# Step 0 of a two-layer graph attention kernel: first keys by feature chunks instead of token halves

## The chip, the cores and the metric

The program runs on all 8 cores of one Trainium2 chip, each core with an eighth of the batch: 16 graphs, as 4 quads of 4 graphs, each quad through two layers. No core talks to another. The metric is device microseconds of the slowest core. PE is TensorE, DVE is VectorE, ACT is ScalarE, POOL is GpSimd, SP is SyncE, whose queue issues most DMAs. "SPq" and "ACTq" in a row are the instructions that issue a DMA.

## The reference

Two layers of the same form run over x of shape (128 graphs, 128 nodes, 512 features); layer 1 has no output projection.

```python
q = (x @ Wq + bq).reshape(b, n, H, HD)          # H = 8 heads of HD = 64
k = (x @ Wk + bk).reshape(b, n, H, HD)
v = (x @ Wv + bv).reshape(b, n, H, HD)
scores = einsum('bqhd,bkhd->bhqk', q, k) / sqrt(HD) + (1 - adj) * -1e9
attn = softmax(scores, axis=-1)
out = einsum('bhqk,bkhd->bqhd', attn, v).reshape(b, n, d)
x = layernorm(x + out @ Wo + bo)                # layer 1: layernorm(x + out)
```

## The kernel before

All projections are done in three products: each float32 operand is split into a high part (rounded to the type that TensorE takes) and a low part (the rest), and hi·hi + hi·lo + lo·hi is summed in PSUM. ACT or DVE makes the high part by a copy, DVE or POOL makes the low part by a subtraction.

A step works on one quad, 512 tokens. x of a quad lies in SBUF with features on the partitions, as 4 chunks of 128 features by 512 tokens (`xt_hi`, `xt_lo`). Keys and queries are each 4 tiles of 128 output features by 512 tokens; a tile is one PSUM bank and 12 matmuls (4 chunks of the contraction, 3 products), and its bank is emptied by ACT (`keys_out`, `queries_out`). After keys and queries come the values of graph 0, the scores, the attention of the quad before, the other values, and in layer 0 the output projection. Each engine runs its own list of instructions, written out by hand, with semaphores between them; no scheduler moves anything. PE's list is `step(s)` for s = 0 to 6 and then `last_step()`.

Step 0 is special, as nothing is in SBUF yet. PE first runs 30 matmuls on a zeroed tile into bank 0 (L720). The loads that the first keys need are 8 of 256 KB: the four graphs of the first quad (`x_raw0` to `x_raw3`, each all 512 features of 128 tokens), and Wk as 4 groups of 128 columns (`k_in[u]`: columns of output tile u, all 4 contraction chunks). Wk's first group is issued from ACT's queue, the rest from SP's, which holds some of them back until an earlier one has landed. The halves of Wq follow on SP's queue, then the small tables, Wv, the next quad's x, Wo.

PE then does keys tile 0 and tile 1 in halves of 256 tokens, in the order (tile 0, graphs 0 and 1), (tile 1, graphs 0 and 1), (tile 0, graphs 2 and 3), (tile 1, graphs 2 and 3): that is `first_unit`, L493. Tiles 2 and 3, and the four query tiles, are the ordinary `feature_unit`, L515. The high parts of graphs 0 and 2 are made by DVE, those of 1 and 3 by ACT; the low parts by POOL and DVE.

Of the kernel before, what the change touches and what calls it, by code (L numbers as in the profile page):

```python
# [21 lines left out]
F32 = mybir.dt.float32  # L22
# [25 lines left out]
def adj_resnorm_kernel(nc, x_tok, x_feat, adj, wts, biases, out):  # L48
# [3 lines left out]
    with ExitStack() as ctx:  # L52
# [96 lines left out]
        x_hi_act = sem("x_hi_act")  # L149
        x_hi_set = sem("x_hi_set")  # L150
        x_lo_first = sem("x_lo_first")
# [44 lines left out]
        X_BEFORE = -2  # L196
# [14 lines left out]
        def columns(t, u):  # L211
            return t[:, :, P * u:P * (u + 1)]

        def key_landing(u):
            return landing[u // 2][:, u % 2 * NC * P:(u % 2 + 1) * NC * P].rearrange("p (c n) -> p c n", c=NC)
# [80 lines left out]
        def load_key_columns(eng, u):  # L296
            eng.dma_start(key_landing(u), columns(wts["k0"].rearrange("(c p) n -> p c n", p=P), u)).then_inc(k_in[u], 16)
# [21 lines left out]
        def _(sp):  # L319
# [4 lines left out]
            def load_first_x(b):  # L324
                sp.dma_start(x_raw[b][:], x_feat[0, b]).then_inc(raw_in[b], 16)
# [6 lines left out]
            def load_raw(s, b, layer):  # L332
# [8 lines left out]
                if s > 1:  # L341
                    sp.wait_ge(x_lo_set, X_BEFORE + QB * (s - 1) + b + 1)
                elif b % 2 == 0:
                    sp.wait_ge(x_lo_set, b // 2 + 1)
                else:
                    sp.wait_ge(x_lo_first, b // 2 + 1)
                sp.dma_start(raw_of(b)[:], src).then_inc(raw_in[b], 16)

            def load_res(a, b):
                if a == LAST:  # L350

                    sp.wait_ge(x_lo_set, X_BEFORE + QB * (LAST + 1))
# [104 lines left out]
            sp.wait_ge(raw_in[3], 16)  # L457
            for tile, n in ((bk_col[0], "bk0"), (bq_col[0], "bq0")):
                sp.dma_start(tile[:], biases[n + "_col"]).then_inc(cols_in, 16)
            sp.wait_ge(k_in[3], 16)  # L460
# [24 lines left out]
        def _(pe):  # L485
            def first_unit(u, m):

                tok = slice(m * T // 2, (m + 1) * T // 2)
                cols = slice(u * P, u * P + P)

                def product(wp, xp, first, last):
                    for c in range(NC):
                        end = pe.matmul(ring[K_BANK[u]][:, tok], wp[:, c, cols], xp[:, c, tok],  # L493
                                        start=(first and c == 0), stop=(last and c == NC - 1))
                    return end

                pe.wait_ge(x_hi_set, m + 1)
                pe.wait_ge(x_hi_act, m + 1)
                pe.wait_ge(k_hi_set, u + 1)
                product(w_hi["k"], xt_hi[0], True, False)  # L500
                pe.wait_ge(x_lo_set, m + 1)
                pe.wait_ge(x_lo_first, m + 1)
                product(w_hi["k"], xt_lo[0], False, False)
                pe.wait_ge(k_lo_set, u + 1)
                end = product(w_lo["k"], xt_hi[0], False, True)
                if m == 1:
                    end.then_inc(k_done, 1)


# [91 lines left out]
            def step(s):  # L601
# [4 lines left out]
                if not first:  # L606
                    pe.wait_ge(x_hi_set, X_BEFORE + QB * s + QB)
                    pe.wait_ge(x_lo_set, X_BEFORE + QB * s + QB)
# [3 lines left out]
                for m in range(NC):  # L612

                    if m == 0:
                        need(pe, masked_set, 2 * QB * s)
                    else:
                        need(pe, v_set, QB * a + m + 1)
# [674 lines left out]
```

## Time and profile before

| | us |
|---|---|
| median of 3 runs (range) | 390.27 (389.39 to 410.61) |
| the profiled execution | 389.89 |
| its span on the slowest core, core 6 | 387.7 |
| spans of the 8 cores | 385.0 to 387.7 |
| first key matmul, core 6 | 7.40 |
| first query matmul, core 6 | 20.93 |

The span runs from the first to the last instruction of a core; the profiled execution's time is 2.2 us longer than it. The profile is of core 6. A matmul's duration in a row includes the end of its pipeline, which overlaps the next one: the pace of a stream is the distance between starts.

### The profile page before, as it was taken

How to read it: one execution, taken by the hardware profiler on the slowest of the kernel's cores; microseconds unless marked ns; L12 is line 12 of the kernel's file. 1: busy time of each engine (PE TensorE's matmuls, PEld its weight loads, DVE VectorE, ACT ScalarE, POOL GpSimd, SP SyncE). 2: the span in 40 equal slices, each digit the busy share in tenths (PEclk: the TensorE clock that was granted, in tenths of full speed). 3: DMA queues.
4: the chain of work that ended last, by engine and by line, in shares of the span. 5: the costliest groups of instructions: out<-in, count | busy, mean ns of one | idle time of the engine just before them, and what ended most of it. 6: DMA issues, size and time to landing. Idle time of an engine off the chain costs nothing.

```text
span 387.7 us, 7589 instructions; the slowest of 8 cores (385.0 to 387.7 us)
## 1 busy us (share of the span) xinstructions
PE 378.9 (98%) x2498; PEld 321.2 (83%) x2498; DVE 253.3 (65%) x936; ACT 213.6 (55%) x699; POOL 175.5 (45%) x173
## 2 busy tenths in 40 slices
PE   8899999999999999999999999999999999999994
PEld 7788888888888888889888898888888888888784
DVE  2663931586932869608589867792399529749975
ACT  2655963594233971428964269233495339538642
POOL 1131458045755429626208627664057404513662
PEclk9999999999999999999999999999999999999999
DMA  6899954613567044679342675356617771674784
GB/s 157 244 294 241 213 167 109 167 31 80 138 188 219 3 108 101 159 188 310 82 141 68 167 187 170 87 151 164 207 42 168 212 233 27 148 188 150 182 228 169
DMA packets 55191, 60.94 MB, mean 157 GB/s; under 512 B 6464, under 2 KB 39488, under 8 KB 55104
## 3 DMA queue, kind: packets, MB, share of 16 engines
q1 hardware_dynamic: 51168, 58.62, 56.9%
q10 hardware_dynamic: 3984, 1.84, 2.0%
q8 instruction: 20, 0.33, 0.4%
q14 instruction: 19, 0.16, 0.2%
HBM read 27.93 MB, written 15.73 MB: 113 GB/s over the span
## 4 chain that ended last, share of the span: by engine, by line
PE 87%; DMA 4%; DVE 3%; POOL 2%; issue 2%; ACTq 1%; ACT 0%; POOLq 0%
PE ring L515 44%; PE ring L524 30%; PE ring L551 8%; PE ring L562 6%; POOL prob L1162 2%; DMA x_raw<-x_feat 1%; DMA prob<-w_k 1%; DMA att_lo<-bv_row 1%; ACTq L311 1%; DVE norm L991 1%; PE ring L493 1%; DVE prob L925 1%; DVE x_raw L985 1%; DVE xt_lo L890 0%; POOL x_res L1182 0%
## 5 line engine op out<-in xcount | busy, mean ns | idle before, releaser
L1162 POOL TENSOR_TENSOR prob<-prob,inv_sum 128x512 f32<-128x512 f32 x64 | 66.9, 1071 | 103.3 <-DVE inv_sum L933 103.3
L925 DVE CUSTOM_DVE_ANT_0 prob<-ring,mask 128x128 f32<-128x128 f32 x256 | 55.3, 285 | 82.5 <-PE ring L551 82.5
L770 ACT ACTIVATE prob<-prob,neg_max 128x128 f32<-128x128 f32 x256 | 99.3, 405 | 11.6 <-DVE neg_max L925 11.6
L750 ACT ACTIVATE k_full<-ring,bk_col 128x512 f32<-128x512 f32 x32 | 37.3, 1220 | 61.6 <-PE ring L515 61.6
L1152 POOL TENSOR_TENSOR xt_lo<-x_raw,xt_hi 128x512 fp32r<-128x512 f32 x30 | 41.7, 1410 | 27.8 <-DVE xt_hi L903 27.8
L770 ACT ACTIVATION_READ_ACCUMULATOR prob<-prob,neg_max 128x1 f32 x256 | 52.4, 205 | 0.0
L756 ACT ACTIVATE q_full<-ring,bq_col 128x512 f32<-128x512 f32 x32 | 22.0, 689 | 54.4 <-PE ring L515 54.4
L515 PE MATMUL ring<-xt_lo,w_hi_q 128*128 128x512 f32 x128 | 49.8, 389 | 0.0
L515 PE MATMUL ring<-xt_hi,w_hi_q 128*128 128x512 f32 x128 | 49.8, 389 | 0.0
L515 PE MATMUL ring<-xt_hi,w_lo_q 128*128 128x512 f32 x128 | 49.8, 389 | 0.0
L524 PE MATMUL ring<-w_hi_v,xt_hi 128*128 128x512 f32 x124 | 49.4, 398 | 0.0
L524 PE MATMUL ring<-w_hi_v,xt_lo 128*128 128x512 f32 x124 | 48.3, 390 | 0.0
L524 PE MATMUL ring<-w_lo_v,xt_hi 128*128 128x512 f32 x124 | 48.3, 390 | 0.0
L515 PE MATMUL ring<-xt_hi,w_hi_k 128*128 128x512 f32 x120 | 46.8, 390 | 0.0
L515 PE MATMUL ring<-xt_lo,w_hi_k 128*128 128x512 f32 x120 | 46.7, 389 | 0.0
L515 PE MATMUL ring<-xt_hi,w_lo_k 128*128 128x512 f32 x120 | 46.7, 389 | 0.0
L1170 POOL TENSOR_TENSOR norm<-norm,minus_half 128x1 f32<-128x1 f32 x32 | 18.6, 582 | 47.7 <-DVE norm L997 44.7
L903 DVE CAST xt_hi<-x_raw 128x512 fp32r<-128x512 f32 x30 | 25.6, 892 | 9.4 <-DMA x_raw<-x_feat 9.4
L551 PEld LDWEIGHTS ring<-k_full,q_full 64*128 64x128 f32 x512 | 29.2, 188 | 2.8 <-issue 2.8
L551 PE MATMUL ring<-k_full,q_full 64*128 64x128 f32 x512 | 30.7, 275 | 0.0
L1157 POOL TENSOR_TENSOR x_res<-x_res,bo_row 128x512 f32<-128x512 f32 x16 | 20.1, 1284 | 21.5 <-DMA x_res<-x_tok 21.5
L524 PEld LDWEIGHTS ring<-w_hi_v,xt_hi 128*128 128x128 f32 x124 | 23.3, 188 | 5.9 <-issue 1.2
(94 smaller groups left out, 696.6 us busy)
## 6 DMA issues: line engine op xcount, KB each, us to landing
x_raw<-x_feat SPq DMA_DIRECT2D x32, 256.0 KB, 6.1
prob_t<-prob SPq DMA_DIRECT2D x64, 128.0 KB, 2.7
prob_t<-prob_t SPq DMA_DIRECT2D x60, 128.0 KB, 2.7
x_res<-x_tok SPq DMA_DIRECT2D x28, 256.0 KB, 4.8
x_feat<-x_turned SPq DMA_DIRECT2D x64, 64.0 KB, 2.1
x_tok<-x_res SPq DMA_DIRECT2D x16, 256.0 KB, 2.4
out<-x_res SPq DMA_DIRECT2D x12, 256.0 KB, 3.0
att_lo<-x_turned SPq DMA_DIRECT2D x24, 64.0 KB, 2.1
```

What stands on the lines that cost most here:

```text
L515: last = pe.matmul(ring[bank][:], wp[:, c, cols], xp[:, c, :], start=(c == 0 and n == 0), stop=(c == NC - 1 and n == 2))
L524: last = pe.matmul(ring[bank][:], xp, wp[:, c, :], start=(c == 0 and n == 0), stop=(c == NC - 1 and n == 2))
L551: last = pe.matmul(ring[2 * b + e][:, c * NODES:(c + 1) * NODES], q_full[rows, c, tok], k_full[rows, c, tok], start=True, stop=True)
L562: last = pe.matmul(ring[att_bank(a, b)][e * HD:(e + 1) * HD, c * NODES:(c + 1) * NODES], v_of(a, b)[:, h * HD:(h + 1) * HD], by_head(prob_ ...
L750: act.activation(key_columns(m), key_bank_view(s, m), ACT.Identity, bias=bk_col[layer_of(s)][:, m:m + 1]).then_inc(k_set, 1)
L756: act.activation(q_full[:, m, :], ring[m][:], ACT.Identity, bias=bq_col[layer_of(s)][:, m:m + 1]).then_inc(q_set, 1)
L770: last = act.activation(prob[b][:, i, n, :], prob[b][:, i, n, :], ACT.Exp, bias=neg_max[b][:, i, n:n + 1], scale=-1.0, accum_out=row_sum[b ...
L903: dve.tensor_copy(features(xt_hi[s % 2], b), raw_view(raw)).then_inc(x_hi_set, 1)
L925: last = dve.tensor_tensor_reduce(prob[b][:, i, n, :], score_bank(b, i)[:, n, :], mask[layer][:], -SCALE, BIG, ALU.add, ALU.min, neg_max[b ...
L1152: pool.tensor_tensor(features(xt_lo[s % 2], b), raw_view(raw), features(xt_hi[s % 2], b).bitcast(F32), ALU.subtract).then_inc(x_lo_set, 1)
L1157: pool.tensor_tensor(x_res[b][:], x_res[b][:], bo_row[:], ALU.add).then_inc(x_res_set, 1)
L1162: pool.tensor_tensor(prob[b][:, i], prob[b][:, i], inv_sum[b][:, i, :].unsqueeze(2).to_broadcast([P, NC, NODES]), ALU.mult).then_inc(norm_ ...
```

## The change

x of the first quad comes from the host in a second layout too, `x_first`: 4 chunks of 128 features by 512 tokens, so that one 256 KB load is one contraction chunk for all 512 tokens. Wk is loaded as 4 row chunks (128 input features by all 512 output columns). Two of these are issued from ACT's queue. All high parts of x are made by DVE, all low parts by POOL, all high parts of Wk by ACT and low parts by DVE. PE takes the chunks in turn; within a chunk it goes over the four key tiles, each in its own bank, so that four sums grow at once. Only in the last chunk are the tiles finished one after another. The queries of step 0 run in two halves of the contraction, the first needing only the first half of Wq. The number of matmuls on the zeroed tile goes from 30 to 22.

```diff
-        def load_key_columns(eng, u):
-            eng.dma_start(key_landing(u), columns(wts["k0"].rearrange("(c p) n -> p c n", p=P), u)).then_inc(k_in[u], 16)
+        def load_key_rows(eng, c):
+            eng.dma_start(key_landing(c), wts["k0"].rearrange("(c p) n -> p c n", p=P)[:, c, :]).then_inc(k_in[c], 16)
...
-            def load_first_x(b):
-                sp.dma_start(x_raw[b][:], x_feat[0, b]).then_inc(raw_in[b], 16)
+            def load_first_x(c):
+
+                sp.dma_start(x_raw[c][:], x_first[c]).then_inc(raw_in[c], 16)
...
             load_first_x(0)
             load_first_x(1)
             sp.wait_ge(raw_in[0], 16)
-            load_key_columns(sp, 1)
             load_first_x(2)
-            sp.wait_ge(k_in[0], 16)
+            load_key_rows(sp, 2)
+            sp.wait_ge(raw_in[1], 16)
             load_first_x(3)
-            sp.wait_ge(raw_in[1], 16)
-            load_key_columns(sp, 2)
-            load_key_columns(sp, 3)
+            load_key_rows(sp, 3)
             sp.wait_ge(k_in[1], 16)
             load_weight("q0", 0, landing[2], w_in[2])
             sp.wait_ge(raw_in[2], 16)
             load_weight("q0", 1, landing[3], w_in[3])
...
+            def first_keys():
+
+                def product(m, c, wp, xp, first=False, last=False):
+                    return pe.matmul(ring[K_BANK[m]][:], wp[:, c, m * P:(m + 1) * P], xp[:, c, :],
+                                     start=first, stop=last)
+
+                for c in range(NC - 1):
+                    pe.wait_ge(x_hi_set, c + 1)
+                    pe.wait_ge(k_hi_set, c + 1)
+                    for m in range(NC):
+                        product(m, c, w_hi["k"], xt_hi[0], first=(c == 0))
+                    pe.wait_ge(x_lo_set, c + 1)
+                    for m in range(NC):
+                        product(m, c, w_hi["k"], xt_lo[0])
+                    pe.wait_ge(k_lo_set, c + 1)
+                    for m in range(NC):
+                        product(m, c, w_lo["k"], xt_hi[0])
+                c = NC - 1
+                pe.wait_ge(x_hi_set, NC)
...
+                for m in range(NC):
+                    product(m, c, w_hi["k"], xt_hi[0])
+                    product(m, c, w_hi["k"], xt_lo[0])
+                    product(m, c, w_lo["k"], xt_hi[0], last=True).then_inc(k_done, 1)
+
+            def first_queries():
+
+                for i in range(2):
+                    pe.wait_ge(w_hi_set, i + 1)
+                    pe.wait_ge(w_lo_set, i + 1)
+                    for m in range(NC):
+                        cols = slice(m * P, (m + 1) * P)
+                        for c in range(2 * i, 2 * i + 2):
...
+                        if i == 1:
+                            last.then_inc(q_done, 1)
...
             pe.wait_ge(idle_set, 1)
-            for n in range(30):
+            for n in range(22):
...
-            load_key_columns(act, 0)
-            key_high(0)
-            first_x_high(1)
-            key_high(1)
-            first_x_high(3)
-            key_high(2)
-            key_high(3)
+            load_key_rows(act, 0)
+            load_key_rows(act, 1)
+            for c in range(NC):
+                key_high(c)
...
-            x_high(0, 0, x_raw[0])
-            key_low(0)
-            first_x_low(1)
-            x_high(0, 2, x_raw[2])
-            key_low(1)
-            first_x_low(3)
-            key_low(2)
-            key_low(3)
+            for c in range(NC):
+                first_x_high(c)
+                key_low(c)
...
-            x_low(0, 0, x_raw[0])
-            x_low(0, 2, x_raw[2])
+            for c in range(NC):
+                first_x_low(c)
```

PE from its start, before (ring7 and ring4 are the banks of key tiles 0 and 1; each row is an instruction or a run of the same, with the semaphores it waits for):

```order
L720 MATMUL ring0<-xt_lo1 128x256 [waits idle_set]
L720 MATMUL ring0<-xt_lo1 128x256 x29
L493 MATMUL ring7<-xt_hi0,w_hi_k 128x256 [waits k_hi_set,x_hi_act,x_hi_set]
L493 MATMUL ring7<-xt_hi0,w_hi_k 128x256 x3
L493 MATMUL ring7<-xt_lo0,w_hi_k 128x256 [waits x_lo_first,x_lo_set]
L493 MATMUL ring7<-xt_lo0,w_hi_k 128x256 x3
L493 MATMUL ring7<-xt_hi0,w_lo_k 128x256 [waits k_lo_set]
L493 MATMUL ring7<-xt_hi0,w_lo_k 128x256 x3
L493 MATMUL ring4<-xt_hi0,w_hi_k 128x256 [waits k_hi_set,x_hi_act,x_hi_set]
```

PE from its start, now:

```order
L721 MATMUL ring0<-xt_lo1 128x256 [waits idle_set]
L721 MATMUL ring0<-xt_lo1 128x256 x21
L476 MATMUL ring7<-xt_hi0,w_hi_k 128x512 [waits k_hi_set,x_hi_set]
L476 MATMUL ring4<-xt_hi0,w_hi_k 128x512
L476 MATMUL ring5<-xt_hi0,w_hi_k 128x512
L476 MATMUL ring6<-xt_hi0,w_hi_k 128x512
L476 MATMUL ring7<-xt_lo0,w_hi_k 128x512 [waits x_lo_set]
L476 MATMUL ring4<-xt_lo0,w_hi_k 128x512
```

The first keys now need one chunk of x and one of Wk for 12 matmuls of 512 tokens over four banks; before, two graphs of x and one column group gave 12 matmuls of 256 tokens into one bank.

SP's queue from its start, before (prob0 to prob3 are the landing places of Wk and Wq):

```order
L325 DMA x_raw0<-x_feat 128x512
L325 DMA x_raw1<-x_feat 128x512
L297 DMA prob0<-w_k0 128x4x128 [waits raw_in0]
L325 DMA x_raw2<-x_feat 128x512
L325 DMA x_raw3<-x_feat 128x512 [waits k_in0]
L297 DMA prob1<-w_k0 128x4x128 [waits raw_in1]
L297 DMA prob1<-w_k0 128x4x128
L321 DMA prob2<-w_q0 128x2x512 [waits k_in1]
L321 DMA prob3<-w_q0 128x2x512 [waits raw_in2]
```

SP's queue from its start, now:

```order
L320 DMA x_raw0<-x_first 128x512
L320 DMA x_raw1<-x_first 128x512
L320 DMA x_raw2<-x_first 128x512 [waits raw_in0]
L291 DMA prob1<-w_k0 128x512
L320 DMA x_raw3<-x_first 128x512 [waits raw_in1]
L291 DMA prob1<-w_k0 128x512
L315 DMA prob2<-w_q0 128x2x512 [waits k_in1]
L315 DMA prob3<-w_q0 128x2x512 [waits raw_in2]
```

One load of Wk has left this queue for ACT's, where it stands right behind the one that was there; the others keep their pairs, and Wq still waits for the second load of Wk.

## Rows read from the trace of the kernel before

**Rows 1.** The page, parts 1 and 2: busy us (share) xcount; busy tenths of 40 slices.

```profile
PE 378.9 (98%) x2498; PEld 321.2 (83%) x2498; DVE 253.3 (65%) x936; ACT 213.6 (55%) x699; POOL 175.5 (45%) x173
...
PE   8899999999999999999999999999999999999994
```

**Rows 2.** The chain of waits, core 6: start us, us, what.

```profile
5.42 5.33 DMA x_raw<-x_feat
11.44 1.42 DVE xt_lo L890
...
15.62 16.35 PE ring L515 x72
...
46.85 21.76 PE ring L515 x96
```

**Rows 3.** Timeline, core 6, to 14 us: start, us, engine, line, operation [idle before].

```profile
1.17 6.39 PE L720 MATMUL ring<-xt_lo 128*128 128x256 f32 x30 [1.17 <-DVE xt_lo L1130]
...
3.87 0.43 DVE L903 CAST xt_hi<-x_raw 128x512 fp32r<-128x512 f32 x1 [2.75 <-DMA x_raw<-x_feat]
...
5.43 0.63 ACT L731 ACTIVATE w_hi_k<-prob 128x512 fp32r<-128x512 f32 x1 [2.92 <-DMA prob<-w_k]
6.09 0.69 DVE L885 TENSOR_TENSOR w_lo_k<-prob,w_hi_k 128x512 fp32r<-128x512 f32 x1 [1.80 <-ACT w_hi_k L731]
...
6.21 0.63 ACT L735 ACTIVATE xt_hi<-x_raw 128x512 fp32r<-128x512 f32 x1 [0.15 <-DMA x_raw<-x_feat]
...
7.40 0.64 PE L493 MATMUL ring<-xt_hi,w_hi_k 128*128 128x256 f32 x4
...
7.88 0.64 PE L493 MATMUL ring<-xt_lo,w_hi_k 128*128 128x256 f32 x4
...
9.47 0.63 ACT L731 ACTIVATE w_hi_k<-prob 128x512 fp32r<-128x512 f32 x1 [2.62 <-DMA prob<-w_k]
...
10.24 0.71 PE L493 MATMUL ring<-xt_hi,w_hi_k 128*128 128x256 f32 x4 [1.24 <-ACT w_hi_k L731]
...
10.62 1.67 POOL L1152 TENSOR_TENSOR xt_lo<-x_raw,xt_hi 128x512 fp32r<-128x512 f32 x1 [4.89 <-DVE xt_hi L903]
...
11.70 0.63 ACT L731 ACTIVATE w_hi_k<-prob 128x512 fp32r<-128x512 f32 x1 [0.29 <-DMA prob<-w_k]
...
13.00 0.63 ACT L731 ACTIVATE w_hi_k<-prob 128x512 fp32r<-128x512 f32 x1 [0.67 <-DMA prob<-w_k]
```

**Rows 4.** Timeline, core 6, 15 to 25 us: Wq low, first query, Wv low.

```profile
15.87 2.58 DVE L880 TENSOR_TENSOR w_lo_q<-prob,w_hi_q 128x1024 fp32r<-128x1024 f32 x2 [1.51 <-ACT w_hi_q L739]
...
20.93 0.39 PE L515 MATMUL ring<-xt_hi,w_hi_q 128*128 128x512 f32 x1
...
23.79 1.23 DVE L880 TENSOR_TENSOR w_lo_v<-prob_t,w_hi_v 128x1024 fp32r<-128x1024 f32 x1 [0.51 <-ACT w_hi_v L739]
```

**Rows 5.** Windows, L720, cores 4, then 6: us, PE (x), PEld (x), PEclk, DMA, GB/s.

```profile
4.00:6.00 2.00, 2.00 (x15) 2.00 (x15) 1.00 0.50 152
...
4.00:6.00 2.00, 2.00 (x11) 2.00 (x11) 1.00 0.86 217
```

**Rows 6.** Cores: span and clock of two of them.

```profile
core 5: 386.8 us, clock 0.997
core 6: 387.7 us, clock 0.998
```

**Rows 7.** Timeline, core 5, then core 7: first query matmul.

```profile
20.40 0.39 PE L515 MATMUL ring<-xt_hi,w_hi_q 128*128 128x512 f32 x1
...
18.67 0.39 PE L515 MATMUL ring<-xt_hi,w_hi_q 128*128 128x512 f32 x1
```

**Rows 8.** Timeline, latest first Wk (core 3) and latest last Wk (core 5).

```profile
5.55 0.63 ACT L731 ACTIVATE w_hi_k<-prob 128x512 fp32r<-128x512 f32 x1 [3.04 <-DMA prob<-w_k]
...
13.61 0.63 ACT L731 ACTIVATE w_hi_k<-prob 128x512 fp32r<-128x512 f32 x1 [1.15 <-DMA prob<-w_k]
```

More of the change, by code:

```diff
@@ L209, in half, with key_landing @@
             return t[:, 2 * h:2 * h + 2, :].rearrange("p c n -> p (c n)")
[L211 to L215, printed above, removed]
+        def key_landing(c):
+            return landing[c // 2][:, c % 2 * D:(c % 2 + 1) * D]
         def features(t, b):
@@ L485, in _ @@
         def _(pe):
[L486 to L507, printed above, removed]
+            def first_keys():
[15 more added lines that the diff above has]
+                pe.wait_ge(x_hi_set, NC)
+                pe.wait_ge(k_hi_set, NC)
+                pe.wait_ge(x_lo_set, NC)
+                pe.wait_ge(k_lo_set, NC)
+                for m in range(NC):
+                    product(m, c, w_hi["k"], xt_hi[0])
+                    product(m, c, w_hi["k"], xt_lo[0])
+                    product(m, c, w_lo["k"], xt_hi[0], last=True).then_inc(k_done, 1)
@@ new lines, in first_queries @@
+            def first_queries():
[5 more added lines that the diff above has]
+                        for c in range(2 * i, 2 * i + 2):
+                            parts = [(w_hi["q"], xt_hi[0]), (w_hi["q"], xt_lo[0]), (w_lo["q"], xt_hi[0])]
+                            for n, (wp, xp) in enumerate(parts):
+                                last = pe.matmul(ring[m][:], wp[:, c, cols], xp[:, c, :],
+                                                 start=(c == 0 and n == 0), stop=(c == NC - 1 and n == 2))
+                        if i == 1:
+                            last.then_inc(q_done, 1)
@@ L611, in step @@
                     pe.wait_ge(w_lo_set, 8)
-                for m in range(NC):
+                if first:
+                    first_keys()
+                    first_queries()
+                for m in range(0 if first else NC):
                     if m == 0:
-                        need(pe, masked_set, 2 * QB * s)
+                        pe.wait_ge(masked_set, 2 * QB * s)
                     else:
-                        need(pe, v_set, QB * a + m + 1)
-                    if first and m < 2:
-                        first_unit(0, m)
-                        first_unit(1, m)
-                        continue
-                    if first:
-                        pe.wait_ge(k_hi_set, m + 1)
-                        pe.wait_ge(k_lo_set, m + 1)
+                        pe.wait_ge(v_set, QB * a + m + 1)
                     keys(s, m)
-                if first or turn:
-                    pe.wait_ge(w_hi_set, 2 if first else 10)
-                    pe.wait_ge(w_lo_set, 2 if first else 10)
-                for m in range(NC):
+                if turn:
+                    pe.wait_ge(w_hi_set, 10)
+                    pe.wait_ge(w_lo_set, 10)
+                for m in range(0 if first else NC):
                     if layer_of(s - 2) == 0:
```

60 lines of the change are left out of this document (27 added, 33 removed).

## The prediction, made before the changed kernel had run

> **What bounds the kernel now.** I read the page first, then the chain of waits, then the timeline of the first 32 us, then windows on single cores. The page shows PE busy for 378.9 of 387.7 us, with less than nine tenths only in the first two slices and the last [rows 1]. So the reader should ask two things of any change here: does it shorten PE's list, and does it let PE start its list sooner. The chain says the same: from 15.62 us on it is PE's own matmuls, 96 of them in 21.76 us, which is 0.227 us each, with keys and queries in every step at that pace [rows 2]. Ahead of that it is made of loads of x and a low part of x. Time saved ahead of the first query matmul is therefore time saved at the end, as long as nothing later becomes the limit.
>
> On core 6, the slowest, the first query matmul starts at 20.93 us [rows 4]. What lies ahead of it is 48 key matmuls' worth of work, 48 x 0.227 = 10.9 us. The first real one starts at 7.40 [rows 3], so 20.93 - 7.40 - 10.9 = 2.6 us are lost between: PE waits 1.24 us for the second column group of Wk (landed at 9.47) and then for the low part of graphs 2 and 3, whose end, 11.44 + 1.42 = 12.86, is on the chain [rows 2, 3]; the rest is that half-width matmuls run at 0.48 us per four (7.40 to 7.88), 0.240 us per 512 columns and not 0.227 [rows 3].
>
> The 7.40 itself is set by the matmuls on the zeroed tile: 30 in 6.39 us from 1.17 on, 0.213 us each for 256 columns [rows 3]. The first key operands were ready earlier, at 5.43 + 0.63 = 6.06 for Wk [rows 3].
>
> **The clock at the start.** 256 columns in 0.213 us are 1.2 columns per ns, the lower of TensorE's levels (1.2 GHz), and 0.120 us per 256 columns, the pace of the first key matmuls, is the upper (2.4 GHz). The PEclk column shows 1.00 in both, so the pace has to be read from counts: in 4 to 6 us core 4 already runs 15 of these matmuls where core 6 runs 11 [rows 5]. The level thus rises at a different moment on each core, after nothing but these matmuls; on core 6 it is up by 7.40.
>
> **The sum.** *The start.* 22 matmuls at 0.213 end at 1.17 + 4.7 = 5.86 us. The first chunk of Wk is issued as before, first on ACT's queue; I give it the landing of before, 5.43, though the next chunk now follows right behind on that queue (the second rival). With the copy of 0.63 and 0.14 us from a copy's end to the matmul (9.47 + 0.63 = 10.10 against 10.24) [rows 3], PE starts at 6.2. The first x chunk has its cast at 3.87 and 0.43 more, the low part on POOL takes at most 1.67 [rows 3], so 5.97, in time for the second group of four. The latest first landing of Wk in any core is 5.55 [rows 8], 0.12 later. So 7.40 becomes 6.2, a gain of 1.2 us, and the bound below is 5.86.
>
> *The clock.* Between 6.2 and 7.3 core 6 still runs at the lower level if the level rises when it did, so 1.1 us do half their work: 0.55 us lost. On a core like 4 nothing is lost. Bounds: 0 and 0.7 (5.86 to 7.3).
>
> *The keys.* 48 full-width matmuls at 0.227 are 10.9 us, if no chunk is late. Chunk 1 is wanted at 6.2 + 0.55 + 2.72 = 9.5, chunk 2 at 12.2, chunk 3 at 14.9. With the landings of before, second Wk 9.47, third 11.70, last 13.00 [rows 3], chunk 1 would begin at 10.24 as the second group did, chunk 2 follows at 12.96 without a wait (11.70 + 0.63 + 0.69 = 13.02 for the low part, wanted 1.8 us later), chunk 3 at 15.7: its x copy stands on DVE behind the low part of chunk 2, so 13.02 + 0.43 + 1.67 = 15.1 with POOL. That is 0.8 us lost, and this is the high bound; the latest last landing, 13.61 on core 5 [rows 8], is still in time. I take no loss, as the second Wk chunk is issued at the start and no longer after the first x has landed at about 3.87, and SP's queue has one load fewer ahead of each that follows.
>
> *The queries.* 48 matmuls as before. Their first half wants the first half of Wq, whose low part is done at about 15.87 + 1.29 = 17.16 and the second at 18.45 [rows 4]; wanted at 17.6 and 23.1. SP now issues them after the second Wk chunk, which should land earlier, so I charge nothing; the cover is 0.4 us for the first half even at the times of before.
>
> *What else moves.* ACT loses two copies of x (0.63 each), DVE gets two more casts and loses two subtractions, POOL has four subtractions in place of two, at most 4 x 1.67 = 6.7 us from 4.3 on, so 11 us where 15 are given. On ACT the four key banks now come within 2 us, and behind them stand the copies of Wv; before, Wv's low part was done at 23.79 + 1.23 = 25.0 [rows 4], and is wanted after the queries, now 17.6 + 10.9 = 28.5. SP's waits for the first two x chunks hold Wq, the masks and Wv, none wanted within 3 us but Wq, above.
>
> So the first query matmul starts at 6.2 + 0.55 + 10.9 = 17.6 in place of 20.93: **3.3 us**. On core 6, 387.7 - 20.93 = 366.8 us follow; on core 5, 386.8 - 20.40 = 366.4 [rows 4, 6, 7]. The cores differ little behind the queries, and their starts draw together, so the slowest core gains what core 6 gains. The profiled execution took 389.89 us, 2.2 more than its span: 386.6. It lies 0.4 below the median of the runs, 390.27, from which the same gain gives 387.0. I forecast **386.7**. Own bounds of this case: start at 5.86 and no clock loss give 16.7, 4.2 us gained, 385.7 from the profile and 385.2 from the fastest run shown (389.39); late chunks give 2.5 us, 387.8 from the median.
>
> **The rivals.** *First chunk late.* The two queues' first loads, four now where three were, share the way in. Three had landed by 6.21 (first x at 3.87, Wk by 5.43, second x by 6.21) [rows 3], about 1.2 us apart; if the first Wk chunk came only as the fourth, at 7.4, PE would start at 8.2, with the clock up, and the queries at 19.1: 1.8 us gained, 388.1 to 388.5. Against it: the first Wk load is ahead of the second on its own queue.
> The Trainium skill, "DMA: Bandwidth & Descriptors", section "Issuing engines are not separate DMA queues", says that loads issued on ACT's and SP's queues run on the same 16 DMA engines and interleave, so that a second issuer saves only issue time. By that rule the earlier issue of the second Wk chunk is no gift, and by it the time would lie nearer to this rival's than to 386.7; the landings of x and Wk in turn, 1.2 us apart [rows 3], fit it.
>
> *The clock stays low: slower.* The change ends the zeroed-tile matmuls 1.7 us earlier on core 6, and PE may wait 0.3 us before the first key matmul and again before the second chunk. If that keeps the level at 1.2 GHz for all keys, a 512-column matmul takes 2 x 0.213 = 0.427 us, 48 take 20.5, and the queries start at 26.7: 5.8 us later, 395.7. The gain is gone if the level rises after about 13.9 us, as every us at the lower level costs half a us. Against it: core 6 kept the upper level through the wait of 1.24 us before 10.24, and core 4's level rose before 6 us, ahead of the new end [rows 3, 5].
> The Trainium skill, "TensorE: Matmul & The Clock Gate", Part 1, states that the lower rate is the default and that activity releases it, which speaks against shortening the row of matmuls that does this. By that rule the time would be this rival's where the release is missed, and the sum's where it is not; the trace shows the rise, not what would have missed it.
>
> *Given back later.* If some wait behind the queries is set by loads alone, the 3.3 us turn into it, and the time is 390. For it: step 0 takes in Wv, Wo and two quads of x meanwhile. Against it: Wv's low part would be ready 3.5 us early even unmoved, and PE is at nine tenths or more in every later slice [rows 1, 4].
>
> **How the numbers follow.** Forecast 0.72 (386.7, within 385.2 to 387.8); first chunk late 0.14 (388.1 to 388.5); given back 0.07 (390); clock low 0.04 (to 395.7); something not seen 0.03. The range 385.2 to 388.5 holds the first two, with the error of the first. 2%, about what a measurement of this kernel can tell from no change, is 7.8 us. No case gains as much: the zeroed-tile matmuls and 48 key matmuls alone take 16.7 us of the 20.93. The whole of the clock case stays under 2% too, and needs queries at the lower level besides to pass it. So faster 0.03, same 0.95, slower 0.02.
>
> **What would show it.** The first key matmul (four banks in turn) near 6.2 us, and no wait over 0.3 us before any chunk; the first query matmul near 17.6 on every core, where before it lay between 18.67 on core 7 and 20.93 [rows 4, 7]; the length behind it still 366 to 367 us; the zeroed-tile matmuls 22 in about 4.7 us. A first key matmul at 8 shows the first rival, key matmuls 0.427 us apart beyond 8 us the second, a later PE wait of some us the third. It would be wrong if chunk 3 came later than 15 us, or Wq later than 17.6.

## The result, and the profile after

| | us |
|---|---|
| before, median of 6 runs (range) | 390.04 (389.08 to 410.61) |
| changed, median of 6 runs (range) | 409.74 (409.34 to 411.72) |
| ratio, with its 95% interval | 1.050 (1.047 to 1.054) |
| span of the profiled execution, slowest core | 408.0 |

The change made the kernel 5% slower in this set of runs; the prediction was 386.7. What differs is the granted clock of TensorE, so runs are told apart below by it: a pair of cores (0 and 1, 2 and 3, and so on) counts as fallen in a run where its mean clock is below 0.97, and the ratios of the experiments are of runs that no such fall on one die made longer.

Two cores of the profiled execution, spans and mean clocks; before, they stood at 0.997 and 0.998 [rows 6]:

```profile
core 4: 405.4 us, clock 0.921
core 5: 408.0 us, clock 0.924
```

The page's first two parts. PE's busy time has grown by 20 us (378.9 in [rows 1]) though it has 32 matmuls fewer: the same work runs slower.

```profile
PE 399.1 (98%) x2466; PEld 337.6 (83%) x2466; DVE 253.7 (62%) x936; ACT 212.8 (52%) x697; POOL 178.7 (44%) x175
...
PEclk9888888888888888899999999999999999999998
```

Windows on core 5: stretch in us, length, then busy time of PE, PEld, DVE, ACT and POOL, PEclk, DMA share, GB/s.

```profile
12.00:14.00 2.00, 2.00 (x10) 1.65 (x9) 0.00 (x0) 0.00 (x0) 1.03 (x1) 1.00 0.93 300
14.00:15.00 1.00, 1.00 (x6) 0.83 (x5) 0.43 (x1) 0.14 (x1) 0.30 (x1) 0.90 0.94 346
...
15.00:20.00 5.00, 4.52 (x18) 3.47 (x17) 3.60 (x4) 4.03 (x5) 0.98 (x1) 0.81 0.59 155
...
120.00:160.00 40.00, 40.00 (x247) 34.16 (x247) 16.51 (x94) 22.68 (x90) 15.11 (x13) 0.81 0.44 119
160.00:200.00 40.00, 40.00 (x247) 33.81 (x247) 23.15 (x77) 11.88 (x28) 20.58 (x18) 0.94 0.64 177
200.00:240.00 40.00, 40.00 (x200) 33.21 (x195) 33.50 (x87) 26.65 (x78) 17.51 (x18) 1.00 0.40 105
```

The granted clock falls to 0.81 within 14 to 15 us, which is neither of the two levels that the prediction knew, and comes back to 1.00 in the slice from 160 to 200, while PE is as busy as before. A mean of 0.94 over 40 us is 12.6 us at 0.81 and the rest at 1, so the fall ends near 173 us. The chain has the price of it:

```profile
16.68 3.41 PE ring L476 x12
20.09 12.60 PE ring L510 x48
...
50.00 25.21 PE ring L520 x96
```

96 matmuls take 25.21 us, 0.263 each, where 96 took 21.76 before [rows 2]. 158 us at that pace do the work of 158 x 0.227 / 0.263 = 136.4: **21.6 us are lost**. Over all six runs 21 of 24 pairs had fallen. The three pairs that kept the clock, in two of the runs, had spans of 383.6 to 386.6. The forecast's span, for the slowest core, was 386.6 - 2.2 = 384.4, so even on these cores part of the gain is missing. Two of the six runs of the kernel before took 410.57 and 410.61. That is the size of this fall, but the clocks of these runs are not on record, so that it was this fall is likely and not shown.

The second finding is the start, on core 5, first key operands and first key matmul (start, us, engine, line, operation, idle before):

```profile
1.17 5.03 PE L721 MATMUL ring<-xt_lo 128*128 128x256 f32 x22 [1.17 <-DVE xt_lo L1123]
...
6.50 0.43 DVE L884 CAST xt_hi<-x_raw 128x512 fp32r<-128x512 f32 x1 [5.38 <-DMA x_raw<-x_first]
6.67 0.63 ACT L732 ACTIVATE w_hi_k<-prob 128x512 fp32r<-128x512 f32 x1 [3.74 <-DMA prob<-w_k]
...
7.45 1.18 PE L476 MATMUL ring<-xt_hi,w_hi_k 128*128 128x512 f32 x4 [1.25 <-ACT w_hi_k L732]
...
14.86 0.63 ACT L732 ACTIVATE w_hi_k<-prob 128x512 fp32r<-128x512 f32 x1 [4.35 <-DMA prob<-w_k]
...
16.68 0.52 PE L476 MATMUL ring<-xt_hi,w_hi_k 128*128 128x512 f32 x1 [0.48 <-DVE w_lo_k L879]
```

The zeroed matmuls end at 6.2, and PE waits 1.25 us for a first x and Wk that arrive at 6.5 and 6.67; before, the latest first Wk of any core was 5.55 and x came at 3.87 on core 6 [rows 3, 8]. The other core of each pair has them in time, as core 0 of the same execution shows:

```profile
4.15 0.43 DVE L884 CAST xt_hi<-x_raw 128x512 fp32r<-128x512 f32 x1 [3.03 <-DMA x_raw<-x_first]
4.32 0.63 ACT L732 ACTIVATE w_hi_k<-prob 128x512 fp32r<-128x512 f32 x1 [1.38 <-DMA prob<-w_k]
...
5.58 1.09 PE L476 MATMUL ring<-xt_hi,w_hi_k 128*128 128x512 f32 x4
```

So it is in all four pairs: first keys at 5.3 to 5.8 on one core, 6.9 to 7.45 on the other, and first queries from 16.53 to 19.92.

### The profile page after: what moved, and what is told of

Read it like the earlier page. It is cut to its first block, busy times and chain, and to the rows that moved or that the text cites. A ratio compares the mean times of both kernels' runs of the same rounds, so it can differ in the third digit from the quotient of the medians.

```text
span 408.0 us, 7521 instructions; the slowest of 8 cores (404.9 to 408.0 us)
## 1 busy us (share of the span) xinstructions
PE 399.1 (98%) x2466; PEld 337.6 (83%) x2466; DVE 253.7 (62%) x936; ACT 212.8 (52%) x697; POOL 178.7 (44%) x175
## 4 chain that ended last, share of the span: by engine, by line
PE 79%; DMA 6%; DVE 4%; SPq 4%; POOL 3%; issue 2%; ACT 2%; POOLq 0%; DVEq 0%
PE ring L520 34%; PE ring L529 30%; PE ring L556 6%; PE ring L567 5%; PE ring L510 3%; SPq L359 2%; DMA prob_t<-prob_t 2%; POOL prob L1155 2%; DMA x_raw<-x_first 2%; DMA prob<-w_k 2%; ACT prob L767 2%; SPq L305 1%; DVE prob L918 1%; POOL x_res L1175 1%; DVE norm L984 1%
## 5 line engine op out<-in xcount | busy, mean ns | idle before, releaser
L529 PE MATMUL ring<-w_hi_v,xt_hi 128*128 128x512 f32 x124 | 51.5, 415 | 0.0
L529 PE MATMUL ring<-w_hi_v,xt_lo 128*128 128x512 f32 x124 | 50.4, 407 | 0.0
L529 PE MATMUL ring<-w_lo_v,xt_hi 128*128 128x512 f32 x124 | 50.4, 406 | 0.0
L1140 POOL TENSOR_TENSOR xt_lo<-x_raw,xt_hi 128x512 fp32r<-128x512 f32 x28 | 38.9, 1408 | 15.3 <-DVE xt_hi L896 15.3
L520 PE MATMUL ring<-xt_hi,w_lo_q 128*128 128x512 f32 x112 | 45.0, 402 | 0.0
L520 PE MATMUL ring<-xt_lo,w_hi_q 128*128 128x512 f32 x112 | 45.0, 402 | 0.0
L520 PE MATMUL ring<-xt_hi,w_hi_q 128*128 128x512 f32 x112 | 45.0, 402 | 0.0
L1163 POOL TENSOR_TENSOR norm<-norm,minus_half 128x1 f32<-128x1 f32 x32 | 19.5, 608 | 52.9 <-DVE norm L990 49.5
L556 PEld LDWEIGHTS ring<-k_full,q_full 64*128 64x128 f32 x512 | 31.3, 200 | 3.0 <-issue 3.0
L556 PE MATMUL ring<-k_full,q_full 64*128 64x128 f32 x512 | 32.9, 287 | 0.0
L1150 POOL TENSOR_TENSOR x_res<-x_res,bo_row 128x512 f32<-128x512 f32 x16 | 20.1, 1285 | 21.6 <-DMA x_res<-x_tok 21.6
L529 PEld LDWEIGHTS ring<-w_hi_v,xt_lo 128*128 128x128 f32 x124 | 24.8, 200 | 5.2
```

The source lines that it names most:

```text
L520: last = pe.matmul(ring[bank][:], wp[:, c, cols], xp[:, c, :], start=(c == 0 and n == 0), stop=(c == NC - 1 and n == 2))
L529: last = pe.matmul(ring[bank][:], xp, wp[:, c, :], start=(c == 0 and n == 0), stop=(c == NC - 1 and n == 2))
L556: last = pe.matmul(ring[2 * b + e][:, c * NODES:(c + 1) * NODES], q_full[rows, c, tok], k_full[rows, c, tok], start=True, stop=True)
L1140: pool.tensor_tensor(features(xt_lo[s % 2], b), raw_view(raw), features(xt_hi[s % 2], b).bitcast(F32), ALU.subtract).then_inc(x_lo_set, 1)
L1150: pool.tensor_tensor(x_res[b][:], x_res[b][:], bo_row[:], ALU.add).then_inc(x_res_set, 1)
L1163: pool.tensor_tensor(rstd[b], var_eps[b], minus_half[:], ALU.pow).then_inc(rstd_set, 1)
```

## Experiments: does the fall belong to the kernel?

Theory one: something in the changed kernel's start brings the clock down (below "A", and "U" where the unbroken stream is meant). Theory two, its rival: the fall follows the chip and the moment alone ("B"). The runs fell on four chips, called 1 to 4 here in the order of use; each had runs of the kernel before beside it. Which chip the result is from is not on record.

**The changed kernel again.** Nothing is edited. On chip 2:

> The changed kernel itself, on this chip, to count on how many pairs of cores the granted clock falls to 0.81. Every theory: on at least half of the pairs, about 410 us; on cores that keep the clock the span is 384 to 387 us.

Measured: 390.34 us (13 runs), ratio 0.998 (0.996 to 1.000); 3 of 52 pairs fell, and not half of them. Three of the 13 runs had a pair at 0.92 and took 408.7 to 410.2; of 23 runs of the kernel before beside it none took 408 to 414, though three took 418 to 447 with wider falls. On chip 3:

> The changed kernel once more, as the mark for the other three on this chip. Cores that keep the clock: spans of 383 to 388 us, slowest core of a run 386.5 to 388.5, so 388.5 to 391 us; where the clock falls, about 410 us. In the profile one core of each pair has its first chunk at 4.0 to 4.3 us and the other at 6.0 to 6.7.

Measured: 397.39 us, ratio 0.998 (0.995 to 1.002). In the trace of the changed kernel on this chip the clock falls to 0.81 in shorter pieces, the first on core 1 of some 15 us. The kernel before has no trace here, but the same mean clock, 0.973, and took 397.66. On chip 4:

> The changed kernel as it is, as the control of this set, beside the kernel before. Theory A (something in the changed kernel's start trips the granted clock to 0.81, but only on some chips): on a chip where it trips, many of its pairs of cores show a mean clock near 0.92, the time is 405 to 411 us, and the kernel before stays near 390. Theory B (the fall has nothing to do with the kernel, and follows the chip and the moment): its share of fallen pairs equals that of the kernel before here, whatever it is, and the ratio is 0.995 to 1.000.

Measured: 390.05 us (13 runs), ratio 0.998 (0.995 to 1.001). Two runs at 409.34 and 411.39 with one pair at 0.92; none between 408 and 414 in 39 runs of the kernel before on this chip. Two more of the 13 took 416 and 442, of a wider fall that the kernel before shows too (2 of 39).

So the 5% is a matter of how often the fall comes, and that was not the same twice: 6 of 6 runs in the result, 5 of 26 on chips 2 and 4. Chip 3 tells nothing, as both kernels have the same mean clock there. But on 2 and 4 none of 62 runs of the kernel before shows this fall, a pair at 0.92 with a time of 408 to 414. That speaks for the kernel's part in it, beside that of the chip and the moment. Counted with the wide falls of 416 us and more it is 7 of 26 runs against 5 of 62.

**A longer row.** On a chip where the changed kernel seldom falls one wants a kernel that does so often. The first one tried had 30 zeroed matmuls, as the kernel before.

```diff
-            for n in range(22):
+            for n in range(30):
```

> The changed kernel with 30 matmuls on the zeroed tile in place of 22. In the changed kernel the granted clock falls to 0.81 some 4 to 9 us after the first key matmul and stays there for about 160 us. Theory 1 (an unbroken run of key matmuls at the start makes the clock fall): the run is as unbroken as before, so the clock falls again, about 410 us. Theory 2 (the shorter row of zeroed-tile matmuls makes it fall): the clock stays at 1.00, 387 to 389 us. Theory 3 (full-width matmuls over four banks in turn make it fall): about 410 us.

Measured on chip 1: 389.4, 409.5, 413.13 and 444.82 us; 6 of 16 pairs fallen (three of them in the run of 444.82), against 0 of 80 of the kernel before. Again on chip 4, beside the control above:

> The changed kernel with 30 matmuls on the zeroed tile in place of 22. The one variant of the first set with many fallen pairs (6 of 16). Theory A: at least as many of its pairs fall as of the control beside it, as the row of unbroken matmuls is longer. Theory B: as few as of the kernel before. Where no pair falls, 390 to 391 us, as 8 x 0.213 = 1.7 us more of zeroed matmuls are covered by the late first chunk on the odd cores (7.4) and cost the even ones about a microsecond.

Measured: 409.38 us, all 8 runs at 409.1 to 410.4 with one to three fallen pairs. None of the 29 runs of the kernel before beside it took 408 to 414, so here the kernel's part is plain. PE has hardly a wait in this variant: on the eight cores the first key starts at 6.37 to 7.24 and PE waits for nothing over 0.31 us up to the first query. Yet in that execution only cores 0 and 1 fell, so a stream without waits is not enough for a fall.

**One pause.** If it is the unbroken stream, a pause must cure it. The added wait holds chunk 1 back until the last chunk of x has its high part; zeroed matmuls, widths, banks and loads stay.

```diff
-                    pe.wait_ge(x_hi_set, c + 1)
+                    pe.wait_ge(x_hi_set, NC if c == 1 else c + 1)
```

The control beside it, the 30 zeroed matmuls without the pause:

> The changed kernel with 30 matmuls on the zeroed tile, as twice before, as the control of the run beside it: then 3 of 4 and 8 of 8 runs had a pair of cores at a mean clock of 0.92, against 0 of 20 and 1 of 29 of the kernel before. Theory U (an unbroken stream of key matmuls in the first 7 us after the first of them is what trips it): again most runs, 409 to 410 us. Theory B (chance of the chip and the moment): no more runs than of the kernel before, and 390 to 391 us.

Measured: 409.37 us; 6 of 8 runs at 409.0 to 411.5, two at 389.5 and 391.2. With the pause:

> The same with one wait more: ahead of its second chunk the tensor engine waits for the high part of the last chunk of x, done at 10.5 to 13.3 us, so it stands still for some 1 to 3 us from about 9.8 us on, as the kernel before does in the same stretch (0.3 to 1.24 us). Number of zeroed matmuls, banks, widths and loads stay. Theory U: hardly a run with a fallen pair where the control has most, and 391 to 392 us, as the pause is paid. Another trip (the zeroed row's length, four banks in turn, full width, the loads): as many fallen pairs as the control, 409 to 411 us. Theory B: as the kernel before.

Measured: 393.5 us (6 runs, 392.9 to 396.3), ratio 1.009 (1.006 to 1.012), **no fallen pair in any run**. Windows of the control on core 0, whose pair fell, then on core 2, whose pair did not, to see how little else differs:

```profile
core 0 of [0, 1, 2, 3, 4, 5, 6, 7], span 407.0 us
...
10.00:11.00 1.00, 1.00 (x6) 0.83 (x5) 0.10 (x1) 0.00 (x0) 1.00 (x1) 1.00 0.59 188
11.00:12.00 1.00, 1.00 (x6) 0.81 (x5) 0.43 (x1) 0.00 (x0) 0.47 (x2) 0.97 1.11 293
12.00:13.00 1.00, 1.00 (x6) 0.83 (x4) 0.30 (x1) 0.63 (x1) 1.00 (x1) 0.81 1.20 283
...
core 2 of [0, 1, 2, 3, 4, 5, 6, 7], span 383.7 us
...
12.00:13.00 1.00, 1.00 (x6) 0.80 (x6) 0.84 (x2) 0.36 (x1) 0.69 (x1) 1.00 1.07 270
```

And with the pause, core 0:

```profile
9.00:10.00 1.00, 0.82 (x4) 0.36 (x2) 1.00 (x3) 0.14 (x1) 0.13 (x1) 1.00 0.99 254
10.00:11.00 1.00, 0.00 (x0) 0.00 (x0) 0.99 (x2) 0.00 (x0) 1.00 (x1) 1.00 1.33 305
...
12.00:13.00 1.00, 1.00 (x4) 0.82 (x5) 0.52 (x1) 0.00 (x0) 1.00 (x1) 0.83 0.55 129
13.00:14.00 1.00, 1.00 (x4) 0.76 (x3) 0.00 (x0) 0.00 (x0) 0.65 (x1) 0.50 0.48 158
14.00:16.00 2.00, 2.00 (x6) 1.56 (x5) 0.00 (x0) 0.43 (x1) 0.00 (x0) 0.50 0.67 213
```

PE stands still for 2.03 us on this core (1.90 to 3.77 on the eight), the level then goes to 0.50 for some 3 us (1.2 GHz) on core 0, and the fall to 0.81 does not come. Its neighbour, core 1, stands still for 2.82 us, keeps 1.00 behind it and does not fall either. The pause costs 2 to 4 us and the low level about 1.5 by an estimate (3 us at half the pace), which would account for 393.5 in place of the 391 to 392 expected. The kernel before has shorter breaks without meaning to: from 8 to 12 us PE is idle for 0.27 us in all on core 7 and for 1.24 on core 6 [rows 3]. A break is not a full protection, if the two runs of it at 410.6 beside the result were this fall. Nor does this show whether it is the standing still, the 0.50 on seven of the eight cores after it, or that the rest of the keys comes later.

**Parts of the change, one at a time.** The kernel before with the shorter row only, on chip 1:

```diff
-            for n in range(30):
+            for n in range(22):
```

> The kernel before with 22 matmuls on the zeroed tile in place of 30. Theory 1: its key matmuls keep their two waits of about 1 us, the clock stays at 1.00, 389 to 390 us. Theory 2: the clock falls, about 410 us. Theory 3: 389 to 390 us.

Measured: 391.12 us, ratio 1.003 (1.001 to 1.005), no fallen pair in 40. The shorter row alone does not trip it. In its profile two cores go to the lower level, core 5 after a wait of 1.52 us and core 2 after waits of 1.3 and 1.8 us for key operands:

```profile
10.00:12.00 2.00, 1.35 (x9) 1.39 (x10) 1.03 (x2) 1.10 (x2) 0.96 (x1) 0.87 1.33 266
12.00:14.00 2.00, 2.00 (x12) 2.00 (x11) 1.93 (x3) 1.30 (x3) 0.71 (x1) 0.50 0.63 224
```

The changed kernel with its key matmuls in halves of 256 tokens, twice (chip 1, then 4):

```diff
-                    return pe.matmul(ring[K_BANK[m]][:], wp[:, c, m * P:(m + 1) * P], xp[:, c, :],
-                                     start=first, stop=last)
+                    for h in range(2):
+                        tok = slice(h * T // 2, (h + 1) * T // 2)
+                        end = pe.matmul(ring[K_BANK[m]][:, tok], wp[:, c, m * P:(m + 1) * P], xp[:, c, tok],
+                                        start=first and h == 0, stop=last and h == 1)
+                    return end
```

> The changed kernel with every key matmul of step 0 split in two of 256 columns (0.120 us each, 0.240 for 512 columns in place of 0.227). Theory 1: the run stays unbroken, about 410 us. Theory 2: about 410 us. Theory 3, if the width is what counts: the clock stays at 1.00, 387 us; if the four banks in turn are: about 410 us.

> The changed kernel with its 48 first key matmuls in halves of 256 tokens, as before the change; the order of chunks, banks and loads stays. Theory A with full-width matmuls at the start as what trips the clock: 390 us and hardly a pair fallen where the control has many. Theory A with another trip (four banks in turn, the loads): as many as the control. Theory B: as the kernel before. Where nothing falls, 389 to 390 us, a ratio of 0.995 to 1.000.

Measured: 389.92, ratio 0.997 (0.995 to 0.998), one fallen pair of 20; then 389.93, ratio 0.998 (0.994 to 1.001), 2 of 12 runs at 409 to 410 (and one at 446), where the control had 2 of 13. The width is not what trips it, as far as so few falls can tell. With eight zeroed matmuls behind each of the first three chunks (chip 1; `zeros` is the loop of L721):

```diff
                 for c in range(NC - 1):
...
+                    end = zeros(8)
```

> The changed kernel with 8 matmuls on the zeroed tile (0.96 us at 0.120 us each) after each of the first three chunks, 24 in all. Theory 1: the breaks keep the clock at 1.00; the time is that of the prediction plus at most 2.9 us, 386 to 390 us. Theory 2: 22 matmuls stand ahead as in the changed kernel, the clock falls, about 412 us. Theory 3: about 412 us.

Measured: 391.29, ratio 1.001 (0.999 to 1.002), one run of 11 at 411 and one at 445. Fewer than the 2 of 4 with the longer row, but the unedited kernel was not run on that chip, so this settles nothing.

**Three that told little on the fall**, on chip 2. All keys later, behind 110 zeroed matmuls; the kernel before with 100; and three products per tile within a chunk (the waits for a chunk's parts first, then hi·hi, hi·lo and lo·hi of one tile before the next).

```diff
-            for n in range(22):
+            for n in range(110):
...
-            for n in range(30):
+            for n in range(100):
...
-                    for m in range(NC):
-                        product(m, c, w_hi["k"], xt_hi[0], first=(c == 0))
...
                     for m in range(NC):
+                        product(m, c, w_hi["k"], xt_hi[0], first=(c == 0))
+                        product(m, c, w_hi["k"], xt_lo[0])
                         product(m, c, w_lo["k"], xt_hi[0])
```

> The changed kernel with 110 matmuls on the zeroed tile, which end near 16 us, after all chunks of x and Wk have landed: the key matmuls start late and run without any wait. Theory 1 (an unbroken run makes the clock fall): it falls at least as often as in the changed kernel, about 418 us. Theory 3 (four banks in turn): the same. Theory 4 (the key matmuls run while the loads, ACT, DVE and POOL are at their busiest, which together makes it fall): it stays at 1.00, about 395 us (26.5 us to the first query, 366.5 behind it, 2.2).

> The kernel before with 100 matmuls on the zeroed tile, which end near 15.6 us: its key matmuls, tile by tile, run without any wait. Theory 1: the clock falls on at least half of the pairs, about 418 us. Theory 3 (four banks in turn) and theory 4 (the loads): it stays at 1.00, about 395 us.

> The changed kernel with the three products of a chunk done tile by tile, as in its last chunk (each chunk waits for its high and low parts together), so that three matmuls in a row go into one bank. Theory 1: it falls about as often as in the changed kernel, or a little less by the longer waits, about 410 us. Theory 3: it stays at 1.00, 388 to 390 us. Theory 4: about 410 us.

Measured: 396.9 us, ratio 1.017 (1.014 to 1.019), no fallen pair in 16; 396.07, ratio 1.014 (1.011 to 1.017), one run of 4 at 451; 391.12, ratio 1.002 (1.001 to 1.004), one run of 10 at 448. The first of these has an unbroken stream too, from 16 us on, and did not fall; but the changed kernel fell there in only 3 of 13, so four runs prove nothing. Where every key operand is there, 48 keys do take 10.9 us on each core (first key 16.47, first query 27.38 on core 5), as the sum had it.

## Experiments: where the gain goes on cores that keep the clock

There the ratio is 0.998 and not the 0.992 of the sum. Three losses stand in the trace of the unedited changed kernel on chip 2. Late cores: core 1 waits at the first key, the last chunk and Wq, and its first query comes at 20.16.

```profile
7.23 1.19 PE L476 MATMUL ring<-xt_hi,w_hi_k 128*128 128x512 f32 x4 [0.99 <-ACT w_hi_k L732]
16.56 0.47 PE L476 MATMUL ring<-xt_hi,w_hi_k 128*128 128x512 f32 x1 [0.84 <-DVE w_lo_k L879]
20.16 0.47 PE L510 MATMUL ring<-xt_hi,w_hi_q 128*128 128x512 f32 x1 [0.60 <-ACT w_hi_q L736]
```

The lower level: cores 3 and 5, after waits of 1.10 and 1.84 us ahead of the first key, run their first matmuls at it. Core 5, whose granted clock is 0.50 from 8 to 10 us:

```profile
7.15 1.80 PE L476 MATMUL ring<-xt_hi,w_hi_k 128*128 128x512 f32 x4 [1.84 <-ACT w_hi_k L732]
8.74 1.91 PE L476 MATMUL ring<-xt_lo,w_hi_k 128*128 128x512 f32 x4
```

The first 12 key matmuls take 4.33 us on core 3 (7.33 to 11.66) and 4.41 on core 5 (7.15 to 11.56), where 12 x 0.227 are 2.7: 1.6 to 1.7 us lost.

Early cores: core 2 has its first query at 17.09, 3 us sooner, and is the slowest all the same (388.3). Its waits from 50 to 80 us (engine, line, releaser: us in total, times, longest):

```profile
DVE prob L918 <- DMA prob_t<-prob: 10.7, 1, 10.7
DVE xt_hi L896 <- DMA x_raw<-x_feat: 10.4, 2, 9.3
...
PE ring L567 <- DVE neg_max L918: 2.2, 2, 1.9
```

DVE waits 9.3 us for the x of the third quad, which is queued on SP behind 3 MB of copies of the second layer's weights. The first turned probabilities, issued at 43.13 behind both, take 16.1 us to land, and SP waits 15.6 us for that before it issues the next. So SP issues the last two graphs' from 67.67 on, though DVE has turned them by 60.84 in spite of its wait. PE runs dry at 70 to 74 us (2.06 us busy of 4.00) and then spends 4 us at a mean clock of 0.57:

```profile
70.00:74.00 4.00, 2.06 (x38) 1.87 (x36) 1.66 (x15) 0.70 (x4) 0.00 (x0) 1.00 0.82 200
74.00:78.00 4.00, 3.71 (x42) 3.31 (x40) 2.72 (x27) 4.00 (x23) 0.00 (x0) 0.57 1.00 198
```

388.3 - 17.09 = 371.2 us follow the first query there, where core 1 has 386.5 - 20.16 = 366.3. On core 0, which starts as early, that landing takes 8.7 us and 366.6 us follow the first query. Three edits were run on chip 3. Loads let in two or three at a time, Wq behind the third pair:

```diff
             load_first_x(0)
-            load_first_x(1)
             sp.wait_ge(raw_in[0], 16)
+            load_first_x(1)
+            load_key_rows(sp, 1)
+            sp.wait_ge(k_in[0], 16)
...
-            sp.wait_ge(k_in[1], 16)
+            sp.wait_ge(raw_in[2], 16)
+            sp.wait_ge(k_in[2], 16)
             load_weight("q0", 0, landing[2], w_in[2])
-            sp.wait_ge(raw_in[2], 16)
...
-            load_key_rows(act, 1)
```

> The changed kernel with its loads let in two or three at a time: x chunk 0 and Wk chunk 0 at the start, the second pair when x chunk 0 has landed, the third when Wk chunk 0 has, the fourth when x chunk 1 has, Wq only after the third pair. Theory A (four 256 KB loads at once make one core of each pair wait for its first chunk, and Wq let in early makes it wait for its last): the first chunk by 5.2 us on every core, the last Wk chunk by 13, the first query by 18.8 us on the slowest core in place of 20.2; 1 to 1.5 us less than the changed kernel. Theory B (the bytes of the start bound the last chunk, whatever their order): last Wk chunk at 13.5 to 15 us again, within 0.5 us of the changed kernel. The clock is not touched by either.

The copies behind the x of the third quad:

```diff
-                if s == 0:
-                    for n in SECOND:
-                        sp.dma_start(w_next[n], wts[n]).then_inc(w_next_out, 16)
...
+                if s == 0:
+                    for n in SECOND:
+                        sp.dma_start(w_next[n], wts[n]).then_inc(w_next_out, 16)
```

> The changed kernel with the three copies of the second layer's weights (1 MB each) issued behind the loads of the third quad's x and not ahead of them. Theory C (on a core that started early, the copies delay that x, DVE waits for it in step 1 ahead of its transposes, and PE waits at 70 us for the turned probabilities): no wait of PE at 70 us on any core, every core that keeps the clock between 366 and 367 us behind its first query, the slowest of them not above 387.0; about 0.5 to 1 us less than the changed kernel over the runs. Rival: the copies then collide with the turned probabilities of step 0 (from 43 us on), and PE waits there; same time or 1 us more.

And both:

> Both edits together: paced loads and late copies. Theories A and C: the first query by 18.8 us on the slowest core and 366.5 us behind it, so a span of 385.3 and 387.5 us where the clock stays at 1.00, 2 to 3 us under the kernel before. Theory B and the rival of C: 389 to 390 us.

Measured: 397.61, 396.89 and 397.96 us, ratios 0.998 (0.995 to 1.001), 0.997 (0.995 to 1.000) and 0.997 (0.994 to 1.000), none of them apart from the 0.998 of the control, and so none of the expected gains shows. The falls on this chip spread the spans of the cores by some 6 us, so it is a poor place to find a gain of one. With the paced loads the first chunk is in by 5.05 on all eight cores and PE starts at 5.63 to 6.04; but chunk 1 then makes some cores wait 0.4 to 2.6 us and Wq, in on the late cores at 16 to 17 us, others 0.3 to 0.9, and the slowest first query is at 21.3 (19.5 with the copies moved as well). With the copies moved DVE's wait for x is gone on all eight cores. On chip 4, with halves (the x that the expectation calls the fourth quad's is the third's):

> The changed kernel with its first key matmuls in halves of 256 tokens, and with the three 1 MB copies of the second layer's weights issued behind the loads of the fourth quad's x in place of ahead of them. The vector engine's wait for that x in step 1 (9.3 us at worst in the changed kernel) should be gone, and the tensor engine's 3.6 us at 70 us on an early core with it. Expected ratio 0.990 to 0.997, 386.5 to 389 us, where no pair falls; no gain over the halves alone if that wait is never the limit on the slowest core.

Measured: 389.10 us (12 runs), ratio 0.996 (0.995 to 0.998), one run at 409. It is the best version here, by its ratio 1.4 us below the kernel before, but its interval overlaps that of the halves alone (0.994 to 1.001). Its slowest core, core 1 (387.9), has no wait for x left, and still this one:

```profile
DVE prob L921 <- DMA prob_t<-prob: 19.1, 1, 19.1
...
PE ring L570 <- DVE neg_max L921: 1.9, 2, 1.2
```

SP waits 15.8 us there for the first turned probabilities to land, as on core 2 of the unedited kernel, and issues the last from 68.95 on. So DVE's wait for x was not what made PE run dry. What both cores share is the 16 us landing; the copies now stand right ahead of it (36.9 to 39 us), and no run was made with them out of the way.

## Why the prediction was wrong, step by step

- **The clock.** The step that failed. It knew two levels, and its rival was the lower one lasting too long at the start; the price of both ended at 395.7. The 21.6 us came from a third, 0.81, that no row of the trace before shows. The hint was in the times: 410.61 among three runs of before is 20 us above its neighbours, the very size of the loss, and belonged in the range as a case with a chance of its own. As for the lower level, the 0.55 us taken for it was not lost in the profile of the result, whose first four matmuls take 0.92 to 1.01 us to the next; on chip 2 two cores lost 1.6 to 1.7. The Trainium skill, "TensorE: Matmul & The Clock Gate", Part 1, tells of a limiter at 13/16 of the clock that takes a whole die once three of its cores run dense matmuls, and holds while the load lasts. The trace agrees on the level, 0.81. It disagrees on the rest: here pairs fell singly (core 0 at 0.925, core 2 at 0.995 on one die), eight dense cores mostly did not trip it, and it let go near 173 us under full load.
- **The start** was mis-sized on one core of each pair: 6.9 to 7.45 instead of 6.2, since the first Wk was not in at 5.43 but at 6.1 to 6.7. That is the rival with the late first chunk (8.2), about half as large. With two loads in flight at the start, in the paced variant, the first Wk was in by 5.05 on all eight cores, where the unedited kernel on the same chip had it at 5.3 to 6.3 on one core of each pair (less late than the 6.0 to 6.7 expected there); so the loads let in beside it made it late. The Trainium skill, "DMA: Bandwidth & Descriptors", section "Issuing engines are not separate DMA queues", says that loads of both queues run on the same engines and interleave. The trace agrees on the late cores only, as the other core of each pair had its first Wk at 4.2 to 4.3, sooner than the 5.43 of before; why one core of a pair goes first is not shown.
- **The keys** took 10.9 us where no chunk was late, as summed. On the latest cores the last chunk was late: ready to copy at 14.86 in the result and 15.06 on chip 2, against 13.61 [rows 8]. The prediction named that bound, 0.8 us, and took nothing; PE lost 0.48 and 0.84 there.
- **The queries.** Wq was charged nothing, as the second Wk chunk "should land earlier". That wait was not what set it: the second Wk chunk was in by 7.8 to 9.0 us on the late cores of chip 2, and the first half of Wq ready to copy at 16.1 to 17.7 only, which cost up to 0.60 us. What delays it there is not shown.
- **Together** the slowest first query went from 20.93 to 19.92 in the result and 20.16 on chip 2: 0.8 to 1.0 us, not 3.3.
- **Given back later** was held at 0.07 and is true on some early cores: 371.2 us behind the first query. Where it is not, 366 to 367 follow, as forecast. The argument against it looked at Wv; what mattered was how late the first turned probabilities land, 16.1 us behind the copies and the third quad's x on core 2 and 8.7 on core 0.
- **The zeroed row**: 22 in 4.3 to 5.1 us, near the 4.7 forecast; it is over before the late operands are ready.

So the forecast failed on the clock, and on cores that keep it on the start and on the loads behind it. What stays open: why the changed kernel fell in every run of the result and in few runs later; why 30 zeroed matmuls make it likelier than 22; what in the pause prevents it; and whether a pause would have helped in the result's set, as it was run on chip 4 only.

## What to carry to other kernels

A single run far above its neighbours can be a state that the kernel is near to, so price it from the gap and give it a chance, above all for an edit that packs the start of TensorE's list more densely on all cores at once. Do not charge a load the landing time of before when more loads are put in flight beside it: look at the later core of each pair, and at what all bytes of the stage allow. After a gain of a few us at the start, look for the next transfer that the later stages take for granted.

## What the runs showed of the hardware

- The granted clock has a level of 0.81 that came 4 to 9 us after the first key matmul, on a pair of cores together, made a 512-column matmul 16% longer (0.263 for 0.227 us), and ended after some 160 us with PE still busy; on chip 3 it came in shorter pieces, the first on core 1 of some 15 us.
- With 30 zeroed matmuls and an unbroken stream behind them it came in 14 of 16 runs on chip 4; with one pause of 1.9 to 3.8 us in it in none of 6.
- Of two cores of a pair, in the profile of the result, one had its first x and Wk at 4.0 to 4.2 and 4.2 to 4.3 us, the other at 6.0 to 6.5 and 6.1 to 6.7, with four loads of 256 KB issued on each at once.
- On core 2 of the changed kernel on chip 2 the first four loads of turned probabilities, issued behind 3 MB of copies and 1 MB of x, took 16.1 us to land; those after them 2.7.
